# Moving the spread of the column maxima behind the next chunk's scores, and GpSimd's low half ahead of its split of ctx

**Profiler page.** How to read it: one execution, slowest core, us unless ns; L and a number is a source line. 1 busy time by engine, 2 the same in 40 slices (tenths; PEclk the granted TensorE clock), 3 DMA queues, 4 the chain that set the end, 5 groups by cost and what they waited for, 6 DMA issues and landing times. The chain is left out here.

```text
span 1756.4 us, 28357 instructions
## 1 busy us (share of the span) xinstructions
PE 1678.8 (96%) x9424; PEld 1319.8 (75%) x9424; DVE 1245.7 (71%) x1747; ACT 988.4 (56%) x1671; POOL 952.0 (54%) x622
## 2 busy tenths in 40 slices
PE   6899999999999999999999999999999997999999
PEld 5677777777777777777777777777777775678888
DVE  3677777776768677777777777777777786956555
ACT  2666665666566656565666566655666562444332
POOL 1647475656565656555565656564656565742220
PEclk9999999999999999999999999999999998989999
DMA  6010101020202020202020202010101002001110
GB/s 233 32 45 26 51 17 61 1 76 1 77 1 76 1 77 1 76 1 77 1 76 1 77 1 76 1 66 12 49 28 39 1 1 77 1 19 37 54 36 24
DMA packets 46354, 70.50 MB, mean 40 GB/s; under 512 B 2144, under 2 KB 41456, under 8 KB 46192
## 3 DMA queue, kind: packets, MB, share of 16 engines
q1 hardware_dynamic: 46192, 68.48, 11.8%
HBM read 67.43 MB, written 1.05 MB: 39 GB/s over the span
## 5 line engine op out<-in xcount | busy, mean ns | idle before, releaser
L239 POOL TENSOR_TENSOR pT_lo<-pex,pT_hi 128x512 fp32r<-128x512 f32 (+1 forms) x416 | 589.7, 1430 | 267.6 <-ACT pT_hi L308 264.5
L302 ACT ACTIVATE sT<-ps_s 128x512 f32<-128x512 f32 (+1 forms) x416 | 248.1, 596 | 534.0 <-DVE smax L437 438.9
L437 DVE TENSOR_TENSOR smax<-ps_s,smax 128x512 f32<-128x512 f32 (+1 forms) x352 | 241.8, 687 | 251.8 <-PE ps_s L524 250.4
L406 DVE TENSOR_TENSOR acc<-acc,pex 128x512 f32<-128x512 f32 (+1 forms) x352 | 382.6, 1087 | 27.9 <-ACT pex L305 15.5
L538 PE MATMUL ps_o<-pT_hi,ctx_hi 128*128 128x512 f32 (+1 forms) x832 | 336.6, 405 | 14.2 <-POOL pT_lo L239 12.3
L524 PE MATMUL ps_s<-qk_hi,ctxT_hi 128*128 128x512 f32 (+1 forms) x832 | 341.5, 410 | 4.3 <-DVE qk_lo L381 3.0
L538 PE MATMUL ps_o<-pT_lo,ctx_hi 128*128 128x512 f32 (+1 forms) x832 | 330.9, 398 | 0.0
L524 PE MATMUL ps_s<-qk_lo,ctxT_hi 128*128 128x512 f32 (+1 forms) x832 | 329.7, 396 | 0.0
L524 PE MATMUL ps_s<-qk_hi,ctxT_lo 128*128 128x512 f32 (+1 forms) x832 | 329.1, 396 | 0.0
L538 PE MATMUL ps_o<-pT_hi,ctx_lo 128*128 128x512 f32 (+1 forms) x832 | 328.2, 395 | 0.0
L423 DVE TENSOR_TENSOR pex<-sT,ps_m 128x512 f32<-128x512 f32 (+1 forms) x416 | 277.1, 673 | 27.5 <-PE ps_m L561 27.5
(11 more groups left out here) (156 smaller groups left out, 2016.7 us busy)
## 6 DMA issues: line engine op xcount, KB each, us to landing
ctx_raw<-in_ctx_dram SPq DMA_DIRECT2D x16, 1536.0 KB, 8.0
ctxT_raw<-in_ctxT_dram SPq DMA_DIRECT2D x15, 1601.0 KB, 6.4
w_raw<-in_experts_dram SPq DMA_DIRECT2D x10, 768.0 KB, 4.8
ctxT_raw<-in_ctxT_dram SPq DMA_DIRECT2D x3, 384.0 KB, 9.5
ctx_raw<-in_ctx_dram SPq DMA_DIRECT2D x16, 65.0 KB
wq<-in_Wq_dram SPq DMA_DIRECT2D x1, 1024.0 KB, 6.0
wkT<-in_WkT_dram SPq DMA_DIRECT2D x1, 1024.0 KB, 8.5
wv<-in_Wv_dram SPq DMA_DIRECT2D x1, 1024.0 KB, 9.2
```

What stands on the lines that cost most here:

```text
L239: pool.tensor_tensor(pT_lo[0:w, m0 % NH_, :], pex[0:w, m0 % NP_, :], pT_hi[0:w, m0 % NH_, :].bitcast(F32), ALU.subtract).then_inc(lo_done, 1)
L302: act.activation(sT[0:w, c, :], ps_s[0:w, BANK[c], :], ACT.Copy).then_inc(s_ready, 1)
L406: dve.tensor_tensor(acc[0:wk, v0 % 2, :], q, p, ALU.add).then_inc(acc_done, 1)
L437: dve.tensor_tensor(smax[0:w, :], ps_s[0:w, BANK[c], :], before, ALU.max).then_inc(max_done, 1)
```

**Timings so far.**

- time, median of 3: 1758.29 us (1756.91 to 1759.32)
- the profiled execution: time, span: 1758.2 us, 1756.4 us
- TensorE (PE) busy: 1678.8 us, 96%
- VectorE (DVE) busy: 1245.7 us, 71%
- ScalarE (ACT) busy: 988.4 us, 56%
- GpSimd (POOL) busy: 952.0 us, 54%
- mean granted TensorE clock: 0.987

**Reference program.**

```python
def _L0_xattn_ref(x, context, Wq, Wk, Wv, Wo):
    q = (x @ Wq).reshape(B, L, H, DH).transpose(0, 2, 1, 3)
    k = (context @ Wk).reshape(B, R, H, DH).transpose(0, 2, 1, 3)
    v = (context @ Wv).reshape(B, R, H, DH).transpose(0, 2, 1, 3)
    scores = jnp.einsum('bhld,bhrd->bhlr', q, k) * SCALE
    attn = jax.nn.softmax(scores, axis=-1)
    out = jnp.einsum('bhlr,bhrd->bhld', attn, v)
    return out.transpose(0, 2, 1, 3).reshape(B, L, INNER) @ Wo
...
x = x + _L0_xattn_ref(_layernorm(x), ctx_1024, Wq, Wk, Wv, Wo)   # B=16, L=64, R=1601, H=16, DH=64
x = x + _L0_attn_ref(_layernorm(x), ...)
x = x + _L0_ffn_ref(_layernorm(x), ...)
```

**Modification.** On GpSimd, the low half of a slot is computed before the split of ctx or ctxT of the same slot, and no longer after it. On TensorE, the transposes that spread `cmax` move from slot c = 0, where they stood behind the product of the earlier unit's chunk, to slot c = 1, behind the scores of chunk 1. Computation, tiles and semaphores are the same.

```diff
@@ gpsimd
             def slot(i, u0, c):
+                if weighed(u0):
+                    w = CW[c]
+                    m0, m = NC * (u0 - 1) + c, i * (4 * NC) + (NC * (u0 - 1) + c)
+                    pool.wait_ge(hi_done, m + 1)
+                    pool.tensor_tensor(pT_lo[0:w, m0 % NH_, :], pex[0:w, m0 % NP_, :],
+                                       pT_hi[0:w, m0 % NH_, :].bitcast(F32), ALU.subtract).then_inc(lo_done, 1)
                 if u0 % 2 == 0 and 2 <= u0 < NU and c == 0:
                     split_ctxT(i * 2 + u0 // 2, 3)
...
                 if u0 % 2 == 1 and u0 < NU - 1 and c in (3, 6, 9):
                     split_ctxT(i * 2 + (u0 + 1) // 2, c // 3 - 1)
-                if weighed(u0):
-                    w = CW[c]
-                    m0, m = NC * (u0 - 1) + c, i * (4 * NC) + (NC * (u0 - 1) + c)
-                    pool.wait_ge(hi_done, m + 1)
-                    pool.tensor_tensor(pT_lo[0:w, m0 % NH_, :], pex[0:w, m0 % NP_, :],
-                                       pT_hi[0:w, m0 % NH_, :].bitcast(F32), ALU.subtract).then_inc(lo_done, 1)
@@ tensor
                     last.then_inc(maxT_ps, 1)
+                if weighed(u0) and c == 1:
+                    pe.wait_ge(cmax_ready, i * 4 + u0)
+                    for j in range(4):
+                        last = pe.transpose(ps_c[:, P * j:P * j + P], cmax[:, j:j + 1].to_broadcast([P, P]), ident[:])
+                    last.then_inc(cmax_ps, 1)
                 if finished(u0) and c == LAG - 1:
...
                 if finished(u0) and c < LAG:
                     weigh(u0 - 2, NC - LAG + c)
-                if weighed(u0) and c == 0:
-                    pe.wait_ge(cmax_ready, i * 4 + u0)
-                    for j in range(4):
-                        last = pe.transpose(ps_c[:, P * j:P * j + P], cmax[:, j:j + 1].to_broadcast([P, P]), ident[:])
-                    last.then_inc(cmax_ps, 1)
```

**Forecast.** TensorE was taken to bound the changed stage; waits of 23.9 and 8 us go, 37 us for pcT and 2 us for the reduction come in, a sum of +7 us: 1764 us, range 1745 to 1775 us.

**Outcome.** Change in run time: +0.28%.

The changed kernel takes 1762.63 us (median of 18 runs, 1758.15 to 1768.10) against 1757.80 us before (18 runs, 1756.28 to 1759.59): a ratio of 1.0028 with a 95% interval of 1.0021 to 1.0036. It is slower by 4.8 us.

The account below looks back on a forecast made before the run.

Parts of the forecast that it names:

- The wait for the reduction goes, and some 2 us of it stay: TensorE before the spread: moved scores cover nearly all 23.9 us of waiting for VectorE; some 2 us where reduction is later.
- TensorE waits about 1.3 us for pcT in each of 29 units, 37 us: TensorE at a unit's first product: the later spread delays ScalarE's pcT copy, adding 37 us over 29 units.
- The low half taken first frees 8 us of 12.3: TensorE before products with ctx: GpSimd's low half first frees 8 of 12.3 us, since ctx's split has no early reader.
- If the chain tightens or the copy does not hold TensorE: Strongest contrary case: both old waits go with nothing in return, about 1730 us; faster by over 0.2% had chance 0.25.

Follow-up runs that it names:

- one more reordering: Changed kernel with both early pcT copies, plus the transposes of the next x tile on TensorE moved from slot 4 to slot 5: 1715.89 us, ratio 0.9763.

**Why the prediction was right.**

The forecast was 1764 us, slower by about 7 us; measured were 1762.6 us, slower by 4.8 us. That the change gains nothing, though it removes nearly all the waits it is aimed at, has the cause that the forecast gave: the wait was moved. What is left of loss on top of that even exchange comes for the most part from a second cause that it didn't have, falls of TensorE's clock behind the new waits. A unit's first product overwrites the PSUM from which the last unit's result, pcT, is copied, and ScalarE copies it only after a chain of work that starts at the spread. The spread now starts behind one more group of scores, so the time won ahead of it is lost again behind it: TensorE's listed waits from 60 to 1370 us went from 36.2 us (23.9 for the reduction, 12.3 for low halves) to 40.3 us, of which 37.8 us are for pcT. Term by term, each with what was forecast first:

- The wait for the reduction goes, and some 2 us of it stay: 1.8 us stayed.
- TensorE waits about 1.3 us for pcT in each of 29 units, 37 us: it was 33.4 us for ScalarE's half in 29 waits and 4.4 us for VectorE's in seven, 37.8 us. That ScalarE's chain sets this is shown: with a split of ctxT put four slots later, which takes 0.94 us of work out of the chain in about half of the units and leaves TensorE's part untouched, the wait for ScalarE's half fell from 33.4 to 20.7 us and the time to 1748.3 us; with the spread one slot later still, the wait grew to some 4 us in 26 units and the time, falls of the clock included, to 1899.9 us; with both copies of pcT a slot earlier the wait all but vanished and the time was 1723.7 us. The forecast saw only ScalarE's copy: with ScalarE's alone taken early, TensorE waited 27.0 us for VectorE's.
- The low half taken first frees 8 us of 12.3: all of the 12.3 us went from the list, and by itself GpSimd's new order gains 10.7 us (1748.0 us). In the whole change it gains only about 3 us of time, going by the ratios with and without it (1.0028 and 1.0044). Part of the difference is that the low half it speeds up is in some units wanted by the very product that then waits for pcT. The larger part seems to be the clock: the profile with the spread moved alone has no fall, the two of the whole change have one and four, and less its fall TensorE gets through the units 8.3 us faster in the whole change than with the spread moved alone (1381.5 against 1389.8 us).
- If the chain tightens or the copy does not hold TensorE, the time is about 1730 us: the copy holds it, and where it was moved out of the way, the time was 1723.7 us, near that figure.

What the forecast had nothing about is TensorE's clock. In units where TensorE waits for ScalarE's copy (1.03 us) and, three matmuls later, for VectorE's (0.63 us), the granted clock sometimes falls to the 1.2 GHz level, and such a unit takes 48.90 us instead of 47.34 us. One profiled execution of the changed kernel had one such unit of seven, another four, with equal waits; the last start on the line of the products came at 1463.1 and 1467.1 us, against 1462.1 us before. Without its falls, at 1.56 us each, the cross attention would end within about 1 us of where it ended before: the exchange of waits alone is nearly even, not +7 us, and as far as these two profiles tell most of the measured 4.8 us lies in the falls. So it is in part luck that 1764 us came within 2 us of the measured time: the sum priced the exchange too high, and falls that it didn't have made up for it. In support, with VectorE's copy alone taken early there were no falls, and the time was 1752.9 us, 9.5 us less, though only 4.4 us of waits had gone. The changed kernel's 18 timed runs point the same way: the six with a mean granted clock of 0.983 to 0.985 took 1764.1 to 1768.1 us, the nine at 0.987 or 0.988 took 1758.2 to 1763.7 us. But that mean holds other stages too (the profiles with one and four falls both have 0.986), so how many falls each run had isn't known, and the split between waits and clock is not settled to the microsecond. Nor do the listed waits account for everything: their sum rose by 4.1 us, while the units from the first transposes of the maximum to the last took, less the fall, half a microsecond less in all (1381.5 against 1382.0 us). Where these 4.6 us lie was not traced.

**What to carry to other kernels.**

Work put ahead of a waiting instruction hides the wait only if nothing behind that instruction becomes late by it: follow the chain from it to the next point where the busy engine must wait, and subtract. Here 8.0 us of chain stood against 8.2 us of TensorE work, so the slack for 1.4 us of moved work was 0.2 us; moving the consumer's release (the copies) along with the spread turned a loss of 5 us into a gain of 35 us, and one more reordering made it 42 us. Where two releases meet at one instruction, price them together: hastening the low half, worth 10.7 us alone, was worth about 3 us when the other release came later and falls of the clock came in (8.3 us over the units without the fall).

**What was not expected of the hardware.**

- Short waits can bring TensorE's clock down: after idle stretches of 1.03 and 0.63 us with three matmuls between them the granted clock was 0.57 over the next 4 us, in one unit of seven in one execution and in four in another. With ScalarE's copy alone taken early, it fell in six units behind a single wait for VectorE's copy (1.81 us in one of them, with a granted clock of 0.66 over 5 us). ScalarE's waits alone, up to 1.4 us, brought no fall in the execution with VectorE's copy taken early. The Trainium skill, "TensorE: Matmul & The Clock Gate", section "What's actually happening", gives the clock two states, 1.2 and 2.4 GHz; the trace agrees, its levels are 0.5 and 1.0. In the section "HAM oscillation — how this bites in real kernels" it describes a wait that recurs at each tile and brings the slow state back each time; the kernel with the spread one slot further shows that, with waits up to 4.2 us and 27 falls in 29 units.
- A copy moved earlier can cost: taking both copies of pcT a slot earlier made the kernel before 19 us slower (1777.5 us), while with GpSimd's new order, the spread in its old place, they gained 8.6 us (1748.0 to 1739.5 us).
- VectorE's additions in SBUF change their length though their operands don't. Those that add a chunk to `acc` took 1087 ns on average before, 947 ns after, 945 ns with GpSimd's order alone and 1066 ns with the spread alone, so here the mean goes with GpSimd's order. The first addition of a unit (two chunks into `acc`) went the other way: 1222 ns before, 2025 after, 1679 with GpSimd's order alone, 1575 with the spread alone. The cause was not tried.
